# Two-pair convolution block: sampling with three results in PSUM and another GpSimd order, read-backs by rows, statistics moved

### What does this kernel compute?

```python
x = x + L0(gn(x))   # super-token attention: 8x8 patches, softmax over 9 neighbours
x = x + L1(gn(x))   # routed grouped 3x3 convolution (16 groups, 4 experts)
x = x + L2(gn(x))   # in_proj, two depthwise 3x3, deformable sampling, scan, layer norm, out_proj
x = x + L3(gn(x))   # masked 3x3 plus 1x1 convolution

def gn(v):          # per group of 2 channels, over all pixels
    return (v - mean(v)) / sqrt(var(v) + eps)
...
# the sampling and the scan of L2, per channel d and pixel l
xd = sum over 4 taps of img[y, x] * weight        # here: 9 products with bilinear weights
h  = exp(delta * A) * h + delta * B * xd
y  = C * h + Ds * xd
out = x + out_proj(layer_norm(y))
```

### What does the change do?

In the sampling stage three results that were written to SBUF are written back into their PSUM banks: the scaled projection (`OB2`), the input of the scan (`BB`) and the scan's product with C (`CB`); TensorE waits for the readers of those banks. GpSimd makes `UU` after two of its four sums instead of after all four. The pair's `bn_stats` of the sampling result is gone from VectorE: its sum is taken by `accum_out` of the residual instruction, its sum of squares by a `Square` on ScalarE. The result of the first convolution is read back by windows of rows over all 128 partitions, after the last write, and TensorE waits for each group of windows as it needs it. The rows for the last convolution are written to DRAM (`rows_spill`) while the sampling runs, and come back by strips into a ring of four buffers, from which ScalarE normalizes into `RAW3`. The next pair is loaded two strips at a time in the first eight strips of the last convolution, and its `bn_stats` are spread over that convolution's strips from the fourth on. The sync names and counts follow.

```diff
-                def back(u):
-
-                    for v in (u, u + 1):
-                        sp.wait_ge(l1_out[v % RING], pair * (UNITS // RING * 16) + (v // RING + 1) * 16)
-                    sp.dma_start(X[u * WCH:(u + 2) * WCH, 1:H - 1, :].rearrange("c (v r) x -> c v (r x)", v=WINDOWS),
-                                 back_spill[:, u * WCH:(u + 2) * WCH, W:(WROW - 1) * W].rearrange(
-                                     "v c n -> c v n")).then_inc(l1_back, 16)
-
                 for u in range(UNITS):
                     sp.wait_ge(l1_res, pair * UNITS + (u + 1))
                     sp.dma_start(back_spill[:, u * WCH:(u + 1) * WCH, :].rearrange("v c (r x) -> (c r) v x", x=W),
-                                 OB1[:, u % RING, :].rearrange("p (v x) -> p v x", x=W)).then_inc(l1_out[u % RING], 16)
-                    if u % 2 == 1 and u >= 3:
-                        back(u - 3)
-                back(UNITS - 2)
-                for w, r, row in ((0, 0, 0), (WINDOWS - 1, WROW - 1, H - 1)):
-                    sp.dma_start(X[:, row, :], back_spill[w, :, r * W:(r + 1) * W]).then_inc(l1_back, 16)
+                                 OB1[:, u % RING, :].rearrange("p (v x) -> p v x", x=W)).then_inc(slot_dma[u % RING], 16)
+                for v in range(RING):
+                    sp.wait_ge(slot_dma[v], pair * (UNITS // RING * 16 + NS // STAGES * 16) + UNITS // RING * 16)
+                for w in range(WINDOWS):
+                    lo, hi = (0 if w == 0 else 1), (WROW if w == WINDOWS - 1 else WROW - 1)
+                    sp.dma_start(X[:, STEP * w + lo:STEP * w + hi, :].rearrange("p r x -> p (r x)"),
+                                 back_spill[w, :, lo * W:hi * W]).then_inc(l1_back if w == 0 else x_in[(w - 1) // 2], 16)
 
...
                 def pair_rows(n):
 
+                    sp.wait_ge(sc_x, pair * NT + (4 * n + 4 + CREDIT))
+                    settle(sp)
                     if n >= 2:
                         sp.wait_ge(moved[n % 2], parts_moved(pair, n - 2))
                         settle(sp)
-                    q, i = n // 4, n % 4
-                    a = 16 * i + 1
-                    sp.dma_start(RAW3[0:C, q, a:a + 16, 1:1 + W],
-                                 X[q * C:(q + 1) * C, 2 * a - 1:2 * a + 30:2, :]).then_inc(moved[n % 2], 16)
-                    lo, hi = (0 if i == 0 else a), min(a + 16, H // 2)
-                    sp.dma_start(RAW3[C:P, q, lo:hi, 1:1 + W],
-                                 X[q * C:(q + 1) * C, 2 * lo:2 * hi - 1:2, :]).then_inc(moved[n % 2], 16)
-
-                sp.wait_ge(sc_x, (pair + 1) * NT + CREDIT)
+                    for q in range(2):
+                        sp.dma_start(rows_spill[q, 0, :, 8 * n + 1:8 * n + 9, :],
+                                     X[q * C:(q + 1) * C, 16 * n + 1:16 * n + 16:2, :]).then_inc(moved[n % 2], 16)
+                        sp.dma_start(rows_spill[q, 1, :, 8 * n:8 * n + 8, :],
+                                     X[q * C:(q + 1) * C, 16 * n:16 * n + 15:2, :]).then_inc(moved[n % 2], 16)
+
+                def stage(S):
+
+                    q, t = S // 8, S % 8
+                    if t == 4 or t == 6:
+                        for n in ((5, 6) if t == 4 else (7,)):
+                            sp.wait_ge(moved[n % 2], parts_moved(pair, n))
+                            settle(sp)
+                    if S >= STAGES:
+                        sp.wait_ge(l3_xn, pair * NS + (S - STAGES + 1))
+                        settle(sp)
+                    lo = 0 if t == 0 else 1
+                    sp.dma_start(STAGE[:, S % STAGES, lo * W:9 * W],
+                                 rows_spill[q, :, :, 8 * t + lo:8 * t + 9, :].rearrange("h c j x -> (h c) (j x)")).then_inc(
+                                     slot_dma[S % STAGES], 16)
+
+                for n in range(PARTS3 - 1):
+                    pair_rows(n)
+                sp.wait_ge(sc_delta, pair * NT + (NT + CREDIT))
                 settle(sp)
+                for S in range(STAGES):
+                    stage(S)
+                pair_rows(PARTS3 - 1)
                 for S in range(NS):
+                    if S + STAGES < NS:
+                        stage(S + STAGES)
                     q, t, k = S // 8, S % 8, S % 2
                     sp.wait_ge(cv_done, pair * NS + (S + 1 + CREDIT))
                     settle(sp)
                     for h in range(2):
                         sp.dma_start(out[bass.ds(pair * P + q * C, C), 16 * t + h:16 * t + 15 + h:2, :],
                                      OBUF[h * C:(h + 1) * C, k, :].rearrange("p (r w) -> p r w", r=8)).then_inc(out_dma[k], 16)
-                    with sp.If(pair < PAIRS - 1):
-                        load_strip(S, nc.s_assert_within(pair * P + P, 0, (PAIRS - 1) * P,
-                                                         skip_runtime_bounds_check_because="the branch was taken"))
+                    if S < NS // 2:
+                        with sp.If(pair < PAIRS - 1):
+                            for c in (2 * S, 2 * S + 1):
+                                load_strip(c, nc.s_assert_within(pair * P + P, 0, (PAIRS - 1) * P,
+                                                                 skip_runtime_bounds_check_because="the branch was taken"))
...
@@ -789,31 +816,32 @@
                 if on(-4):
                     dve.wait_ge(sc_rs, after(T - 4))
                     dve.wait_ge(sc_proj, after(T - 4))
-                    dve.tensor_tensor(RS2, PSUM[:, OB2, :], RS2, ALU.mult).then_inc(sc_t, 1)
+                    dve.tensor_tensor(PSUM[:, OB2, :], PSUM[:, OB2, :], RS2, ALU.mult).then_inc(sc_t, 1)
                 product(1)
                 if on(-4):
                     dve.wait_ge(sc_t, after(T - 4))
-                    dve.scalar_tensor_tensor(out=xch(c - 4), in0=img(RS2), scalar=OUTB[:, :], in1=xch(c - 4),
-                                             op0=ALU.add, op1=ALU.add).then_inc(sc_x, 1)
+                    dve.scalar_tensor_tensor(out=xch(c - 4), in0=img(PSUM[:, OB2, :]), scalar=OUTB[:, :], in1=xch(c - 4),
+                                             op0=ALU.add, op1=ALU.add,
+                                             accum_out=sum_at[:, bass.ds(c - 4, 1)]).then_inc(sc_x, 1)
                 product(2)
                 if on(-2):
 
                     dve.wait_ge(sc_u, after(T - 2))
                     dve.wait_ge(sc_bc, after(T - 2))
-                    dve.tensor_tensor(UU, UU, PSUM[:, BB, :], ALU.mult).then_inc(sc_bx, 1)
+                    dve.tensor_tensor(PSUM[:, BB, :], UU, PSUM[:, BB, :], ALU.mult).then_inc(sc_bx, 1)
                 product(3)
                 if on(-2):
                     dve.wait_ge(sc_bx, after(T - 2))
                     dve.wait_ge(sc_da, after(T - 2))
                     first = isinstance(c, int) and c == 2
-                    dve.tensor_tensor_scan(HH[:, k, :], DA, UU, SM[:, 12:13] if first else HH[:, 1 - k, CH - 1:CH],
+                    dve.tensor_tensor_scan(HH[:, k, :], DA, PSUM[:, BB, :], SM[:, 12:13] if first else HH[:, 1 - k, CH - 1:CH],
                                            ALU.mult, ALU.add).then_inc(sc_h, 1)
 
                     dve.wait_ge(sc_h, after(T - 2))
-                    dve.tensor_tensor(UU, HH[:, k, :], PSUM[:, CB, :], ALU.mult).then_inc(sc_hc, 1)
+                    dve.tensor_tensor(PSUM[:, CB, :], HH[:, k, :], PSUM[:, CB, :], ALU.mult).then_inc(sc_hc, 1)
                     dve.wait_ge(sc_hc, after(T - 2))
                     dve.wait_ge(sc_proj, after(T - 3))
-                    dve.scalar_tensor_tensor(out=YY, in0=XS[:, k, :], scalar=vc("Ds"), in1=UU,
+                    dve.scalar_tensor_tensor(out=YY, in0=XS[:, k, :], scalar=vc("Ds"), in1=PSUM[:, CB, :],
                                              op0=ALU.mult, op1=ALU.add).then_inc(sc_y, 1)
...
                 product(6)
-                if on(-4):
-                    dve.wait_ge(sc_x, after(T - 4))
-                    stats(c - 4, c - 4)
                 product(7)
...
-                for m in range(POOL_SUMS):
+                add(0)
+                add(1)
+                if on(-1):
+
+                    pool.wait_ge(sc_delta, after(T - 1))
+                    pool.wait_ge(sc_bx, after(T - 2))
+                    pool.wait_ge(df_add, summed(T - 1, POOL_SUMS - 1, POOL_SUMS))
+                    pool.tensor_tensor(UU, RL, XS[:, (k + 1) % 2, :], ALU.mult).then_inc(sc_u, 1)
+                for m in range(2, POOL_SUMS):
                     add(m)
-                if on(-1):
-
-                    pool.wait_ge(sc_delta, after(T - 1))
-                    pool.wait_ge(sc_y, after(T - 2))
-                    pool.tensor_tensor(UU, RL, XS[:, (k + 1) % 2, :], ALU.mult).then_inc(sc_u, 1)
...
+                if on(-4):
+
+                    act.wait_ge(sc_x, after(T - 4))
+                    if c > 4:
+                        act.wait_ge(stats_done, pair * (2 * NT) + NT + (c - 4))
+                    act.activation(JUNK2,
```

(117 more changed lines are left out.)

6 lines of the change are left out of this document (3 added, 3 removed).

### What did one profiled run look like?

The page is one execution under the profiler, slowest core; times in us unless marked ns, Lnnn a source line. Parts: engine busy times, 40 slices in busy tenths (PEclk is TensorE's granted clock), DMA queues, the critical chain, the costliest instruction groups (busy, mean ns, idle before and its releaser), DMA issues.

```text
span 2876.6 us, 29506 instructions
## 1 busy us (share of the span) xinstructions
PE 2366.0 (82%) x8311; PEld 1242.0 (43%) x8311; DVE 2005.9 (70%) x3313; ACT 1411.9 (49%) x2140; POOL 1089.9 (38%) x967
## 2 busy tenths in 40 slices
PE   3897769598978888885968967696999688888778
PEld 2496535244443333332426955352445333333233
DVE  5544656398857999994555447464988499999844
ACT  2732443286754655552335325334767455556422
POOL 2200009171006777762211000273700277777422
PEclk9898889799989999998978989897999799999889
DMA  4000277600000000008620004593000000000083
GB/s 159 1 1 1 70 263 140 109 0 1 1 1 0 1 1 0 1 1 143 157 53 1 0 1 159 192 179 52 1 0 1 2 1 0 1 1 0 15 140 80
DMA packets 126847, 138.76 MB, mean 48 GB/s; under 512 B 3895, under 2 KB 106943, under 8 KB 123351
## 3 DMA queue, kind: packets, MB, share of 16 engines
q1 hardware_dynamic: 126679, 136.82, 20.4%
HBM read 64.65 MB, written 55.38 MB: 42 GB/s over the span
## 4 chain that ended last, share of the span: by engine, by line
PE 45%; DVE 18%; issue 12%; POOL 10%; DMA 7%; ACT 5%; SPq 1%; DVEq 1%; ACTq 0%; POOLq 0%
PE PSUM L1912 9%; PE PSUM L2090 7%; POOL BIG L887 6%; PE PSUM L668 6%; POOL BIG L895 4%; DVE BIG L785 3%; DMA BIG<-X 3%; DVE BIG L809 3%; PE PSUM L1955 2%; PE PSUM L2148 2%; PE PSUM L2104 2%; PE PSUM L2142 2%; PE PSUM L1969 2%; PE PSUM L1972 2%; PE PSUM L2130 2%
## 5 line engine op out<-in xcount | busy, mean ns | idle before, releaser
L1040 DVE SCALAR_TENSOR_TENSOR PSUM<-BIG,VECS,PSUM 128x1024 f32<-128x1024 f32 x272 | 350.4, 1288 | 117.0 <-PE PSUM L1912 110.8
L785 DVE TENSOR_TENSOR BIG<-PSUM,BIG 128x512 f32<-128x512 f32 x576 | 381.6, 683 | 45.9 <-PE PSUM L970 25.4
L887 POOL TENSOR_TENSOR BIG<-BIG 128x512 f32<-128x512 f32 x256 | 326.0, 1274 | 139.4 <-DVE BIG L830 109.9
L709 POOL TENSOR_TENSOR BIG<-TOEP,BIG 128x384 f32<-128x384 f32 x84 | 97.1, 1182 | 607.9 <-DVE BIG L1438 607.9
L1912 PE MATMUL PSUM<-BIG,WDW 128*128 128x512 f32 x704 | 317.2, 600 | 9.0 <-ACT BIG L1823 9.0
L970 PE MATMUL PSUM<-BIG,SELB 120*128 120x512 bf16 x576 | 222.4, 388 | 76.4 <-DVE BIG L785 51.6
L976 PE MATMUL PSUM<-BIG,CSTS 128*128 128x512 f32 x512 | 265.5, 600 | 0.0
L868 POOL TENSOR_TENSOR BIG<-BIG 128x96 f32<-128x96 f32 x192 | 69.0, 385 | 381.4 <-ACT BIG L929 381.4
L1912 PEld LDWEIGHTS PSUM<-BIG,WDW 128*128 128x128 f32 x704 | 132.4, 191 | 168.5 <-issue 157.1
L2090 PE MATMUL PSUM<-BIG 128*128 128x381 f32 (+1 forms) x576 | 190.6, 495 | 15.2 <-DVE BIG L716 15.2
L970 PEld LDWEIGHTS PSUM<-BIG,SELB 120*128 120x128 bf16 x576 | 55.4, 97 | 322.3 <-DVE BIG L785 229.3
(11 more groups left out here) (347 smaller groups left out, 5284.3 us busy)
## 6 DMA issues: line engine op xcount, KB each, us to landing
spill<-X SPq DMA_DIRECT2D x18, 1024.0 KB, 6.0
back_spill<-BIG SPq DMA_DIRECT2D x32, 576.0 KB, 7.2
X<-x SPq DMA_DIRECT2D x32, 512.0 KB, 7.0
out<-BIG SPq DMA_DIRECT2D x64, 256.0 KB, 3.6
X<-back_spill SPq DMA_DIRECT2D x16, 1008.0 KB, 14.6
BIG<-X SPq DMA_DIRECT2D x24, 512.0 KB, 9.3
BIG<-fc SPq DMA_DIRECT2D x8, 1024.0 KB, 10.1
BIG<-X SPq DMA_DIRECT2D x4, 544.0 KB, 9.7
```

Source lines behind the costliest of these rows:

```text
L709: eng.tensor_tensor(to.rearrange("p (x c r) -> p x c r", x=3, r=WROW), TOEP[:, y].unsqueeze(1).unsqueeze(1).broadcast_to([P, 3, WCH, WROW] ...
L785: dve.tensor_tensor(img(o), img(PSUM[:, (k + q) % 2, :]), pch(c, XBASE, dy, dx), ALU.mult).then_inc(df_p, 1)
L887: pool.tensor_tensor(XS[:, k, :], XS[:, k, :], product_buffer(q), ALU.add).then_inc(df_add, 1)
L1040: return dve.scalar_tensor_tensor(out=rows8(to), in0=strip(c, base, dy, dx), scalar=vc(weights, j), in1=rows8(acc), op0=ALU.mult, op1=ALU.add)
```

### How long did it take before?

| quantity | value |
|---|---|
| median of three runs | 2883.4 us (2878.47 to 2885.42) |
| the profiled execution's own time | 2878.39 us |
| its span | 2876.6 us |
| PE busy | 2366.0 us, 82% |
| DVE busy | 2005.9 us, 70% |
| ACT busy | 1411.9 us, 49% |
| POOL busy | 1089.9 us, 38% |
| mean granted clock of PE | 0.926 of full speed |
| chain of waits by engine | PE 45%, DVE 18%, issue 12%, POOL 10%, DMA 7%, ACT 5% |

### Did it help?

New time over old: 0.9586, so faster.

The changed kernel takes 2763.67 us (median of four runs, 2755.89 to 2767.06) against 2881.55 us for the kernel before, also over four runs: a ratio of 0.9586, 95% interval 0.9562 to 0.9611, so 118 us less. It was forecast at 2742 us.

The account below looks back on a forecast made before the run. The prediction took VectorE to bound the 13.35 us sampling step, with TensorE first after the change. Savings of 86 (sampling), 27 (last convolution), 20 (between pairs) and 8 (read-back) sum to 141 us, giving 2742 us, range 2700 to 2795.

Parts of the forecast that it names:

- the four terms: Savings over the whole kernel: sampling 86 us, last convolution 27, between the pairs 20, first convolution's read-back 8; sum 141 us.
- Sampling: 86 us forecast: Sampling stage, 64 steps: a step falls from 13.35 to 12.0 us, TensorE then coming first; 86 us less.
- 1.9 us of work and waits: Leaving VectorE each sampling step: residual's loss 0.7 us, wait for GpSimd's product 0.6, statistics 0.6 when pipelined.
- the case it made for a slower kernel: Extra waits add 64 us, read-back by rows and strips 30, statistics gain 20: about 2957 us; slower, chance 0.04.
- Read-back: 8 us forecast: After the first convolution: three windows are enough to start, perhaps 4 us a pair, 8 us less in all.
- Last convolution: 27 us forecast: Last convolution: 16 us a pair less, 32 in all, minus 5 us for bandwidth in pair 0.
- Between the pairs: 20 us forecast: Between the pairs: about 20 us of statistics, once, goes into VectorE's slack in the last convolution.

### Why the prediction came out near, and which steps of it missed

The prediction said 2742 us, 141 us less; the kernel takes 2763.67 us against 2881.55, 118 us less. Direction and range held, but two of the four terms were far off and cancelled in part, which is luck: had the read-back brought the 8 us of the forecast and not 39.8, the time would have been about 2795 us, the upper edge of the stated range of 2700 to 2795.

**What made the kernel faster.** The largest single cause is the read-back of the first convolution's result: TensorE now starts its projections when the first window of rows is in, and no longer waits for the whole of it. With the read-back put back as before the changed kernel took 2799.44 us, so 36 us of the 118 are shown to be this part's. By first and last starts in the traces, the spans differ by 115.3 us: 39.8 us between the first convolution and the depthwise ones, 32.4 in the sampling, 28.5 in the last convolution, 19.7 between the pairs, less 5.1 lost elsewhere. The last convolution and the stretch between the pairs were read from the traces alone; no run put either back.

**Sampling: 86 us forecast, 32 measured. This is the step that failed.** The prediction held VectorE to be the limit of a 13.35 us step, took 1.9 us of work and waits from it, and let TensorE come first at 12.0 us, a figure in which the projection's new wait for the residual had no price of its own; the case it made for a slower kernel did put the extra waits at 1 us a step. The work did go: the residual fell from 1469 to 742 ns and VectorE's busy time from 12.61 to 11.45 us a step. But no engine's work set the step. In the chain of the kernel before GpSimd's sums and product held 37% of the stage (24.2 and 13.0%), in one loop with VectorE's scan; the 12.61 of 13.35 us busy hid that, as part of it was a residual stretched by GpSimd.

What shortened this loop was GpSimd's product: it took 1.72 us where it overlapped the residual, and 1.28 us in the changed kernel with GpSimd's old order alone put back, whose step was 12.90 us, 0.45 less than 13.35. So nearly all of the half microsecond won is there with the old order too, and the new order adds only 0.05 as long as the second loop, below, stands. That the product was slow because of the residual is an inference from their times; no run put the residual's SBUF operand back together with the old order.

And the change closed a second loop. Writing the scaled projection back to its PSUM bank made the next projection wait for the residual; behind it the second sum on TensorE is late, and with it VectorE's fourth product and the scan. This loop is 12.85 us. With the projection moved behind the second sum and nothing else changed the kernel took 2710.96 us, a step of 11.93 us: the forecast 12.0 us, and 53 us of the 54 that were missing. With GpSimd's old order put back alone it took 2778.0 us; with the old order and the later projection together it took 2776.3 us, a step of 12.91 us. So the loops stand side by side, and cutting one of them uncovers the other.

**The three results in PSUM.** The prediction held that a residual with one operand in PSUM loses no time to GpSimd, and that was right. With the scaled projection alone back in SBUF the residual took 1428 ns again, and still the kernel was 24 us faster (2740.08 us), as TensorE then waits only for the scaling. The Trainium skill, "SBUF — State Buffer", section "SBUF: two separate sides", says that a VectorE operation with two inputs in SBUF and a GpSimd operation that reads SBUF exclude each other, the later one blocked for the whole instruction; the trace agrees, with 1428 to 1469 ns against 742 for the residual.

**Read-back: 8 us forecast, 39.8 measured.** The prediction saw that a few windows are enough to start, and gave it 4 us a pair without working out when they land. This term was mis-sized. The reads go at 389 to 429 GB/s over all 128 partitions, where sixteen channels at a time, put back, ended at 68 to 133 GB/s; so the first window is there when the group norm ends, and the whole wait, 18.6 us in pair 0, falls away. Some of the rest is TensorE's clock: from its first projection to its first depthwise matmul it took 13.3 and 11.8 us in the two pairs, at a granted clock of 0.51 (near the level of 1.2 GHz) and 0.61, and now 10.3 and 10.2 us at 0.82 and 0.83. The runs do not tie this to the wait: with TensorE made to wait for all windows it was 10.0 and 10.2 us, and with the early start kept and only GpSimd's old order put back 13.8 and 11.7 us, at 0.50 and 0.65. With TensorE made to wait for all windows the kernel took 2795.8 us, 32 us more: the early start is nearly all of it, the rate by itself about 4 us, but it is by rows and at this rate that an early start can be made.

**Last convolution: 27 us forecast, 28.5 measured.** The forecast took matmul time (112.5 us) plus 13 us of group norm and first columns, 16 us less a pair, and 5 us off where the next pair is loaded. In pair 1 that is what came: 12.2 us from the start of the last residual to the first matmul, then 112.5 us without a pause, and 17.8 us are won. In pair 0, where the next pair is loaded, it was 14.2 and 117.7 us, and 10.7 us are won: ScalarE waits 53.3 us in 11 times for strips from DRAM (30.9 us in 11 times in pair 1), and there these waits are in the chain that ended last, 21.6% of it from 1285 to 1405 us. That difference was read from the traces and not put to a test of its own.

```profile
2639.75 112.52 PE PSUM L695 x256
```
```profile
ACT BIG L1915 <- DMA BIG<-rows_spill: 53.3, 11, 6.7
```

The first is the chain of pair 1, the second the waits of pair 0.

**Between the pairs: 20 us forecast, 19.7 measured.** Before, 30.4 us lay between the last matmul of pair 0 and the first of pair 1, and VectorE's `bn_stats` filled most of them; now 10.7 us are left, and the `bn_stats` fit beside the strips of the last convolution. This too was read from the traces.

### What carries over to other kernels?

When several engines are each busy for 80 to 95% of a pipelined step, ask the chain of waits which loop closes the step, and price every new wait as an edge of such a loop: here 0.5 us of a step were won and another 0.9 lay in where one matmul stood in TensorE's order. Keeping a result in its PSUM bank halved the instruction that read it beside GpSimd (1428 ns from SBUF, 742 from PSUM), but turns the bank's next writer into a waiter for its last reader; move that writer back in its engine's order (53 us here), or leave the result in SBUF (24 us here). A bulk transfer between two stages is worth cutting along the axis in which the next stage consumes it, with a consumer that waits piece by piece: 36 us here, of which 32 went when TensorE waited for all pieces.

### What did the runs show of the hardware?

A read from DRAM into all 128 partitions in pieces of 7 KB ran at up to 429 GB/s in a slice, 8.4 MB in about 20 us, with no other transfer beside it; read sixteen partitions at a time, begun beside the writes, at 68 to 363 GB/s with the writes counted in, and at 68 to 133 GB/s at the end. The Trainium skill, "DMA: Bandwidth & Descriptors", section "Where 436 GB/s comes from", gives 435 GB/s as the limit of the SBUF side and about 358 GB/s for what one core gets from HBM, and takes the latter as binding for such a transfer, though it also names a 16 MB transfer measured at 425 GB/s. The 389 to 429 GB/s here lie above the 358 and under the 435.

GpSimd's two subtractions of 128x320 (lines 875 and 877 before, 900 and 902 after) fell from 1481 and 996 ns to 791 and 792 ns. Before, the first ran from 1158.12 to 1159.60 us beside the scan (1157.74 to 1159.01) and the second began at 1160.18 us beside line 816, both with two inputs in SBUF then; that this is why is an inference from the times, not tested by itself. The changed kernel:

```profile
L902 POOL TENSOR_TENSOR BIG<-BIG 128x320 bf16<-128x320 f32 x22 | 17.4, 792 | 12.7 <-ACT BIG L948 12.7
L900 POOL TENSOR_TENSOR BIG<-BIG 128x320 f32<-128x320 f32 x22 | 17.4, 791 | 12.8 <-ACT BIG L946 12.8
```

Taking the sum with the residual (`accum_out`) cost a separate read of 83 ns on VectorE, against 684 ns for the `bn_stats` that it replaces.
